# Attention on pairs of heads in the two row halves of the array, with float32r parts

### What does this kernel compute?

```python
h = unfold(x, 7, 7, stride 3, pad 3) @ W.T + b             # 16 x 720 x 128
h = h + attn(layernorm(h))                                 # rotary q, k; 8 heads of 16
# second layer, on x = layernorm(h):
scores = einsum('bqhd,bkhd->bhqk', q, k) / sqrt(16)
o = einsum('bhqk,bkhd->bqhd', softmax(scores), v) @ Wo + bo
t = layernorm(x + o) * g + b
idx, gw = argmax / max of softmax(t @ gate_W + gate_b)
out = gw * (gelu(t @ W1[idx] + b1[idx]) @ W2[idx] + b2[idx])
h = h + out
```

### Which lines change?

q and k are split into two float32r parts (a rounded one and the rest), and three products of them are stacked on 48 rows. A pair of heads shares a stack: one head on rows 0 to 49, the other on rows 64 to 113, and rows 48 and 49 of each half carry the maximum in two parts. A score or maximum step is two products, one in each row half, into two neighbouring PSUM banks; one exponential and one maximum then work on both banks (120x720). The ring has three slots of two banks. The maxima of a unit (24 now) are turned by six products for all four heads, copied once by ScalarE to a line buffer, and four DMAs bring them to the stacks. The weighted sums are made in two pieces of 180 columns, one after each pair's scores. The maxima of units are laid out anew over the steps: 19 of every 24.

```diff
-TERMS = ((0, 0), (0, 1), (1, 0), (1, 1), (0, 2), (2, 0))
+TERMS = ((0, 0), (0, 1), (1, 0))
-RING = 6
+RING = 3
+GP = GH // 2
+EVEN_STEPS, ODD_STEPS, ROWS_LAG = (0, 9), (9, 19), 1
@@ stacking by SyncE
-                    sp.dma_start(stack[i][HD * r:HD * (r + 1), :, h, :],
-                                 parts[HD * h:HD * (h + 1), qp:4 + kp:3 + kp - qp, :]).then_inc(stacked[h], 16)
+                    sp.dma_start(stack[i][row + HD * r:row + HD * (r + 1), p, :, :].bitcast(F32),
+                                 parts[HD * h:HD * (h + 1), qp:3 + kp:2 + kp - qp, :].bitcast(F32)).then_inc(stacked[p], 16)
+        def stack_maxima(sp, u):
+            sp.wait_ge(read[slot(use)], filled(use))
+            for j in range(GH):
+                row = TROWS * (j % 2) + SROWS
+                sp.dma_start(stack[i][row:row + MAX_PARTS, GP * g + j // 2, 0, :].bitcast(F32),
+                             max_line[MAX_PARTS * j:MAX_PARTS * (j + 1), :].bitcast(F32)).then_inc(rows_in, 16)
@@ maxima and scores on TensorE
-                mm(half(use)[0:KB, :], stack[i][0:SROWS, 0, h, qb * KB:(qb + 1) * KB],
-                   stack[i][0:SROWS, 1, h, cols(hf)]).then_inc(full[slot(use)], 1)
+                for r in range(2):
+                    rows = slice(TROWS * r, TROWS * r + SROWS)
+                    last = mm(both(use)[0:KB, r, :], stack[i][rows, p, 0, qb * KB:(qb + 1) * KB],
+                              stack[i][rows, p, 1, cols(hf)], tile_position=(TROWS * r, 0))
-                mm(half(use)[0:KB, :], stack[i][:, 1, h, kb * KB:(kb + 1) * KB],
-                   stack[i][:, 0, h, cols(qh)]).then_inc(full[slot(use)], 1)
+                if s == 0 and pp == 0:
+                    pe.wait_ge(rows_in, (u + 1) * ROWS_IN)
+                for r in range(2):
+                    rows = slice(TROWS * r, TROWS * r + KROWS)
+                    last = mm(both(use)[0:KB, r, :], stack[i][rows, p, 1, kb * KB:(kb + 1) * KB],
+                              stack[i][rows, p, 0, cols(qh)], tile_position=(TROWS * r, 0))
@@ turning the maxima
-                    for b in range(HB):
-                        last = mm(bank(use)[SROWS:C, b * KB:(b + 1) * KB], rmp[:, j * NB + HB * hf + b, :], minus[:],
-                                  tile_position=(0, SROWS))
+                for b in range(NB):
+                    last = mm(both(use)[0:GH * MAX_PARTS, b // HB, b % HB * KB:(b % HB + 1) * KB],
+                              rmp[:, b, :, :].rearrange("p j n -> p (j n)"), minus[:])
@@ weighted sums
-                    last = mm(BANKS["O"][32 * j:32 * (j + 1), 0, 0:HL], V[i][:, kb, GH * g + j, :],
-                              P[pair_no(u, s, j // 2) % NP][:, j % 2, :], start=(kb == 0), stop=(kb == NB - 1),
+                at = slice(PIECE * piece, PIECE * (piece + 1))
+                    last = mm(BANKS["O"][32 * j:32 * (j + 1), 0, at], V[i][:, kb, GH * g + j, :],
+                              P[pair_no(u, s, j // 2) % NP][:, j % 2, at], start=(kb == 0 and piece == 0), stop=(kb == NB - 1),
@@ order of a step on TensorE
-                    for j in range(GH):
-                        scores(u, s, j)
-                        for n in more[j:j + 1]:
-                            maxima(u + 1, n)
-                        if j == 1:
-                            chain_steps(u, s, 0)
-                    if (u, s) != (0, 0):
-                        weighted(*((u, s - 1) if s else (u - 1, STEPS - 1)))
-                    for n in more[GH:]:
-                        maxima(u + 1, n)
+                    for pp in range(GP):
+                        scores(u, s, pp)
+                        for v, n in some[pp:pp + 1]:
+                            maxima(v, n)
+                        before_step(u, s, pp)
+                        if pp == 0:
+                            chain_steps(u, s, 0)
+                    for v, n in some[GP:]:
+                        maxima(v, n)
@@ ScalarE
-                nc.scalar.activation(P[n % NP][:, j % 2, :], half(use)[0:KB, :], ACT.Exp, scale=SCALE).then_inc(read[slot(use)], 1)
+                nc.scalar.activation(P[n % NP], both(use)[0:KB], ACT.Exp, scale=SCALE).then_inc(read[slot(use)], 1)
-                    nc.scalar.activation(stack[i][SROWS:C, 0, GH * g + j, cols(hf)], half(use)[SROWS:C, :],
-                                         ACT.Copy).then_inc(read[slot(use)], 1)
+                nc.scalar.activation(halves(max_line[:, :]), both(use)[0:GH * MAX_PARTS], ACT.Copy).then_inc(read[slot(use)], 1)
@@ VectorE
-                nc.vector.tensor_reduce(rm[u % 2][:, n // 2, n % 2:n % 2 + 1], half(use)[0:KB, :], AX.X,
+                nc.vector.tensor_reduce(rm[u % 2][:, 2 * pp:2 * pp + 2, qb, hf:hf + 1], both(use)[0:KB], AX.X,
                                         ALU.max).then_inc(read[slot(use)], 1)
```

More of the change, by code:

```diff
@@ L79 @@
 BIG_TAPS = 40
-TERMS = ((0, 0), (0, 1), (1, 0), (1, 1), (0, 2), (2, 0))
-FIRST_LOW = 4
+TERMS = ((0, 0), (0, 1), (1, 0))
 SROWS = HD * len(TERMS)
-MAXROW = C - 3
-STACK_IN = 16 * len(TERMS)
-PART_STEPS = 5
+MAX_PARTS = 2
+TROWS = C // 2
+KROWS = SROWS + MAX_PARTS
+STACK_IN = 2 * 16 * len(TERMS)
+ROWS_IN = 16 * GH
+PIECE = HL // 2
 PIECES = ("q", "qp", "k", "kp", "v")
@@ L105, in first_max, with max_steps, rows_at @@
     return range(lo * MAXIMA // MAX0_TAPS, hi * MAXIMA // MAX0_TAPS)
[L108 to L115, removed]
-def next_max(u, s):
[L120 to L139, removed]
+ROWS0_AT = MAX0_AT + MAX0_TAPS + ROWS_AFTER
+EVEN_STEPS, ODD_STEPS, ROWS_LAG = (0, 9), (9, 19), 1
+def max_steps(v):
+    if v == 1:
+        return 0, 9
+    start, end = ODD_STEPS if v % 2 else EVEN_STEPS
+    base = (v - 1 - v % 2) * STEPS
+    return base + start, base + end
+def next_max(u, s):
+    at, found = u * STEPS + s, []
+    for v in range(1, UNITS):
+        start, end = max_steps(v)
+        if start <= at < end:
+            lo, hi = ((at + d - start) * MAXIMA // (end - start) for d in range(2))
+            found += [(v, n) for n in range(lo, hi)]
+    return found
+def rows_at(u, s):
+    return [v for v in range(1, UNITS) if max_steps(v)[1] - 1 + ROWS_LAG == u * STEPS + s]
 def first_chain(t):
@@ L210 @@
 POOL_AT = (
[L211 to L214, removed]
+    {"normalise.0": (2, 1), "normalise.1": (3, 0), "low.0": (6, 0), "low.1": (8, 1)},
+    {"normalise.0": (0, 0), "low.0": (2, 1), "normalise.1": (5, 1), "low.1": (8, 1)},
     {"normalise.0": (0, 1), "normalise.1": (5, 1)},
@@ L244 @@
 GATE_STEPS, HOT_STEP, SLOT_STEP, EXPERT_STEP, SPREAD_STEP = 22, 6, 15, 20, 21
-def row_uses(u, heads):
-    return [f"rows{u}.{j}.{hf}" for j in heads for hf in range(2)]
 def step_uses(u, s):
-    ahead, more = ([f"max{u + 1}.{n}" for n in some] for some in next_max(u, s))
-    rows = row_uses(*heads_in(u, s))
-    order = ahead + (rows if s == 0 else [])
-    for j in range(GH):
-        order += [f"s{u}.{s}.{j}"] + more[j:j + 1]
-    return order + more[GH:] + (rows if s else [])
+    some = [f"max{v}.{n}" for v, n in next_max(u, s)]
+    order = []
+    for pp in range(GP):
+        order += [f"s{u}.{s}.{pp}"] + some[pp:pp + 1]
+    return order + some[GP:] + [f"rows{v}" for v in rows_at(u, s)]
 def slot_uses():
@@ L267, in use @@
         if at is None:
-            at, ring = f"T{ring % RING}", ring + 1
+            at, ring = f"D{ring % RING}", ring + 1
         table[name] = (at, used.get(at, 0))
@@ L279, in slot_uses @@
             use(f"max0.{n}")
[L280 to L283, removed]
+        if t == ROWS0_AT:
+            use("rows0")
     for u in range(UNITS):
@@ L320, in before, with pair_no, unit_pairs @@
     return USES[name][1]
-def pair_no(u, s, pair):
-    return (u * STEPS + s) * 2 + pair
+def pair_no(u, s, pp):
+    return (u * STEPS + s) * GP + pp
+def unit_pairs(g):
+    return range(GP * g, GP * (g + 1))
 LOADS = {
@@ L356, in cols @@
             return slice(hf * HL, (hf + 1) * HL)
-        ring = psum("ring", [128, RING, 512])
-        BANKS = {f"T{n}": ring[:, n:n + 1, :] for n in range(RING)}
+        ring = psum("ring", [128, 2 * RING, 512])
+        BANKS = {f"D{n}": ring[:, 2 * n:2 * n + 2, :] for n in range(RING)}
+        BANKS |= {f"T{n}": ring[:, n:n + 1, :] for n in range(2 * RING)}
         BANKS |= {"O": psum("O", [128, 1, 512]), "CV": psum("CV", [128, 1, 512])}
@@ L369, in half, with both @@
             return BANKS[slot(use)][:, 0, 0:HL]
+        def both(use):
+            return BANKS[slot(use)][:, :, 0:HL]
         K = {name: sb(name, shape) for name, shape in LOADS.items()}
@@ L388, in sb_early @@
                 return early.enter_context(nc.sbuf_tensor(name, shape, dt))
-            big = sb_early("big", [C, 2 * H * L], BF16)
-            parts = sb_early("parts", [C, 6, L], BF16)
+            w_staged = sb_early("w_staged", [C, BIG_TAPS * C])
+        with ExitStack() as early:
+            def sb_early(name, shape, dt=F32):
+                return early.enter_context(nc.sbuf_tensor(name, shape, dt))
+            big = sb_early("big", [C, H // 2, 2, L], F32R)
```

(153 more changed lines are left out.)

111 lines of the change are left out of this document (45 added, 66 removed), and 7 rows, old and new, of the table ACT_AT.

### What does the profiler show before the change?

The page is one execution under the profiler, slowest core; times in us unless marked ns, Lnnn a source line. Parts: engine busy times, 40 slices in busy tenths (PEclk is TensorE's granted clock), DMA queues, the critical chain, the costliest instruction groups (busy, mean ns, idle before and its releaser), DMA issues.

```text
span 562.2 us, 10100 instructions; the slowest of 8 cores (555.5 to 562.2 us)
## 1 busy us (share of the span) xinstructions
PE 505.3 (90%) x3260; PEld 354.1 (63%) x3260; DVE 343.3 (61%) x727; ACT 301.5 (54%) x737; POOL 122.4 (22%) x251
## 2 busy tenths in 40 slices
PE   0799999999998799997999989998889978999996
PEld 0799988998654344553445534444446567989995
DVE  2858059188688495884967848776763224557542
ACT  3100011101566767888668887776676758635552
POOL 3020002201255212234123332221230212121110
PEclk9999999999999999999999999998999979979999
DMA  8945100232000235002350013340000000000000
GB/s 219 274 134 164 45 10 35 45 69 47 1 2 0 60 69 143 2 1 44 71 136 26 1 32 74 67 117 0 2 2 1 1 1 1 3 0 28 1 1 26
DMA packets 18263, 27.50 MB, mean 49 GB/s; under 512 B 5180, under 2 KB 13228, under 8 KB 18213
## 3 DMA queue, kind: packets, MB, share of 16 engines
q1 hardware_dynamic: 18213, 26.87, 18.8%
HBM read 17.27 MB, written 0.74 MB: 32 GB/s over the span
## 4 chain that ended last, share of the span: by engine, by line
PE 73%; DVE 8%; ACT 6%; issue 5%; DMA 3%; POOL 3%; SPq 1%; POOLq 0%; ACTq 0%; DVEq 0%
PE ring L559 34%; PE CV L559 30%; PE O L559 8%; DVE rm L1112 4%; ACT P L898 2%; DMA parts<-x 2%; POOL rmp L1382 1%; POOL parts L1405 1%; DMA stack_second<-parts 1%; POOL rm L1386 1%; ACT stack_second L890 1%; DVE rm L1121 0%; ACT big L890 0%; DVE xc L1073 0%; DVE sq L1075 0%
## 5 line engine op out<-in xcount | busy, mean ns | idle before, releaser
L1112 DVE TENSOR_REDUCE rm<-ring 120x1 f32<-120x360 f32 x384 | 184.1, 525 | 73.0 <-PE ring L559 69.2
L898 ACT ACTIVATE P<-ring 120x360 f32<-120x360 f32 x384 | 154.9, 476 | 49.9 <-PE ring L559 48.0
L559 PE MATMUL CV<-x_parts,wch 128*128 128x360 f32 x392 | 116.6, 365 | 19.8 <-DVE x_parts L1055 17.6
L559 PE MATMUL ring<-stack_second 96*120 96x360 bf16 (+1 forms) x384 | 97.8, 333 | 5.2 <-ACT P L898 3.4
L559 PE MATMUL ring<-big 96*120 96x360 bf16 (+1 forms) x384 | 97.4, 326 | 4.9 <-ACT P L898 2.9
L559 PEld LDWEIGHTS CV<-x_parts,wch 128*128 128x128 f32 x392 | 74.1, 195 | 23.6 <-issue 20.6
L559 PEld LDWEIGHTS ring<-stack_second 96*120 96x120 bf16 (+1 forms) x384 | 47.9, 134 | 55.1 <-issue 31.0
L559 PEld LDWEIGHTS ring<-big 96*120 96x120 bf16 (+1 forms) x384 | 48.6, 132 | 42.6 <-issue 22.0
L559 PE MATMUL CV<-x_parts,wcl 128*128 128x360 f32 x196 | 67.4, 344 | 0.0
L1382 POOL CAST rmp<-rm 120x6 bf16<-120x6 f32 x96 | 20.2, 211 | 150.7 <-DVE rm L1121 124.9
L948 ACT ACTIVATE P<-ring,b 128x120 f32<-128x120 f32 x104 | 28.9, 360 | 25.0 <-PE ring L559 22.9
(11 more groups left out here) (153 smaller groups left out, 615.0 us busy)
## 6 DMA issues: line engine op xcount, KB each, us to landing
raw<-x SPq DMA_DIRECT2D x8, 594.0 KB, 4.8
big<-parts SPq DMA_DIRECT2D x96, 45.0 KB, 2.1
stack_second<-parts SPq DMA_DIRECT2D x96, 45.0 KB, 2.1
w<-c_w SPq DMA_DIRECT2D x16, 256.0 KB, 5.6
big<-w_conv SPq DMA_DIRECT2D x5, 512.0 KB, 12.8
raw<-x SPq DMA_DIRECT2D x3, 540.0 KB, 4.2
iota<-c_iota SPq DMA_DIRECT2D x1, 731.2 KB, 10.4
out<-hc SPq DMA_DIRECT2D x2, 360.0 KB, 2.3
```

The costliest lines, as they stand in the source:

```text
L559: return nc.tensor.matmul(out_ap, lhsT, rhs, start=start, stop=stop, skip_group_check=True, **kw)
L898: nc.scalar.activation(P[n % NP][:, j % 2, :], half(use)[0:KB, :], ACT.Exp, scale=SCALE).then_inc(read[slot(use)], 1)
L1112: nc.vector.tensor_reduce(rm[u % 2][:, n // 2, n % 2:n % 2 + 1], half(use)[0:KB, :], AX.X, ALU.max).then_inc(read[slot(use)], 1)
```

### What were the times without the change?

| what | value |
|---|---|
| time, median of 3 runs | 562.33 us (561.93 to 566.93) |
| profiled execution, its own time (span) | 562.2 us, slowest of 8 cores (555.5 to 562.2) |
| TensorE products busy | 505.3 us, 90% |
| VectorE busy | 343.3 us, 61% |
| ScalarE busy | 301.5 us, 54% |
| GpSimd busy | 122.4 us, 22% |
| chain that ended last | PE 73%, DVE 8%, ACT 6%, issue 5%, DMA 3%, POOL 3% |
| VectorE reductions for the maxima | 384, 184.1 us busy |
| ScalarE exponentials of the scores | 384, 154.9 us busy |

### What happened to the run time?

The kernel now needs 16.2% more time.

| | before | after |
|---|---|---|
| time, median | 563.05 us (561.93 to 566.93, 4 runs) | 659.99 us (654.04 to 665.79, 4 runs) |
| ratio after / before | | 1.162, 95% interval 1.156 to 1.168 |
| span of the profiled execution, slowest core | 562.2 us | 652.1 us |
| mean granted TensorE clock, by core | 0.976 to 0.991 | 0.791 to 0.800 |
| TensorE busy | 505.3 us | 589.7 us |

The account below looks back on a forecast made before the run. The attention was taken to be bound by TensorE. Per step 0.36 us for pairs, 0.12 for turning maxima and 0.05 for waits, less 0.15 for weighted sums, made 0.38, 36 us in all: 527 us, 80% between 504 and 555.

Parts of the forecast that it names:

- about 2 us of DMA for the maxima come into the open: Before the attention's first step: about 2 us of DMA for the maxima no longer hidden, a cost.
- new short waits: In the attention's steps: three ring slots and weighted sums closely following the exponential bring short waits; no separate size given.
- The term of the pairs: Attention step on TensorE: four pairs replace eight products, 0.22 us a pair with its change of tiling, 0.88 us a step.
- the convolution's 0.18 us for one float32r product: Price of a 360-column float32r product in the convolution, 0.18 us, from which a pair was put at 0.22 us.
- The expected 0.36 us a step: Attention step on TensorE: saving from four pairs in place of eight score and maximum products, 0.36 us.
- 0.38: Whole expected saving per attention step in us, 36 us in all over 96 steps.
- the two pieces of the weighted sums: Attention step on TensorE: twice as many products and two more changes of tiling add 0.15 us to 0.74 us.
- the 0.72 and 0.85 expected: Attention on two banks: an exponential on ScalarE takes 0.72 us and a reduction on VectorE 0.85 us.
- The waits of TensorE for GpSimd's casts: Attention step: fewer such waits save 0.05 us a step.
- The prediction's worst case: Attention: row halves do not run together, eight products take 1.44 us a step, some 20 us more, 582 us; slower 0.12.
- the 3 us: Beside the second convolution, where maxima also lie: some 3 us saved.

### Why was the prediction wrong?

**The main cause, which the prediction did not have: the granted clock.** The forecast was 527 us (504 to 555), and the kernel takes 660 against 563 before. Every duration in its sum was one at full clock, and a loss of clock was put at nothing, without a reason. In the changed kernel the clock is at its lower level (1.2 in place of 2.4 GHz) for 260 to 275 us of each core's span, against 13 to 29 us before. A step of the attention (four pairs of score and maximum products and the weighted sums in two pieces) takes 3.28 us there and 2.15 us at full clock, so a microsecond at half clock loses 0.34 us. For the profiled core, with 253 us at half clock between the first and the last exponential, that is 87 us. Counted in whole steps it is less: those 253 us hold 58 steps, 4.37 us each, and a core at full clock took 3.11 us a step in the kernel with the DMA waits ordered away, which makes 73 us. The steps took 381 us against 300 before. The clock's loss, 73 to 87 us by these two estimates, and 12 us of waits for the stacks make up the whole slowdown of the steps, 81 us.

**What keeps the clock down, once a wait has brought it down, is that the attention's products use few of the array's rows, as row tiles.** Shown for the kernel before: with its score and maximum products placed as row tiles on 64 and 48 rows in place of 128 and 96, their number, columns, type, banks and order the same, it took 714.6 us in place of 565.4, and was at half clock for 236 to 332 us. Whether it is the rows or the change between tilings that goes with them, no run tells. For the changed kernel it is an inference, by exclusion. With the weighted sums in one piece it was still at half clock for 193 to 247 us (641.1 us). With bfloat16 in place of float32r it was for 179 to 217 us (625.4 us), and with its waits for DMA ordered away for 111 to 214 us (626.9 us). What brought the clock back fits it: in the changed kernel all 34 rises between the first fall and 455 us, on eight cores, came while four of the chain's products on 128x128 ran in a row or within 1.5 us of their end. Not settled is how much work on all rows it takes: one such product more per pair of score products did not bring the clock back (719.4 us), while with the eight per step of the kernel before it was back within 7 us. Nor were the pairs themselves tried on all rows.

**What begins a fall is a wait.** The prediction had "about 2 us of DMA for the maxima come into the open" and "new short waits". In fact TensorE stood still for 4.5 us for the maxima's DMA and for 12.2 us in three places for the stacks. Their DMAs are issued one behind another at 0.6 us each, and the last lands 3.5 us after its issue. After each that came at full clock, the clock was at half for 37 us or more, and 40 us at half clock lose 12 to 14 us by the estimates above: the wait of 4 us costs more by what follows it than by itself. Ordered away, these waits gave back 27 us, and later, shorter waits began falls in their place, on one core after waits of no more than 0.9 us.

The Trainium skill ("TensorE: Matmul & The Clock Gate", Part 1) has the clock at 1.2 or 2.4 GHz, set by how busy the engine has been, with sustained work bringing it back to the upper level. The two levels and the falls after idle time agree with the trace. The recovery does not: TensorE was busy for 5.00 of 5 us in window after window from 320 to 345 us, at a clock of 0.50. By these measurements, being busy is not enough, and how much of the array the products use counts too.

**The term of the pairs was mis-sized: 0.32 us each in place of 0.22.** At full clock four pairs take 1.27 us (0.52 and 0.75), against 1.24 us for the eight products that they replace. The step that failed was to take the convolution's 0.18 us for one float32r product and to let two row halves overlap wholly. They overlap in part: in one half of a step a pair costs 0.26 us. In the other it costs 0.37, where TensorE also waits for the exponential that frees one of three ring slots. The expected 0.36 us a step is therefore nothing. Even with the clock at full all the time the gain is small: in a stretch of 148 us at full clock (the kernel with the DMA waits ordered away, one core) a step took 2.99 us against 3.10 before, 0.11 us and not 0.38. Over 96 steps that would be 11 us and not 36, and over all of that core's steps at full clock, 3.11 us each, nothing is left of it.

The Trainium skill ("TensorEngine Tiling (Array Packing)", Theoretical Speedup) gives up to twice the speed where 64 rows suffice. Two float32r products of 0.18 us against a pair of 0.26 us make 1.4 times here, and against bfloat16 products on all rows nothing is gained.

**Right in the prediction:** the two pieces of the weighted sums cost 0.88 us at full clock, as forecast (0.74 and 0.15). ScalarE and VectorE lost 32 and 15 us of work, the exponential on two banks takes 0.77 us and the reduction 0.91, a little over the 0.72 and 0.85 expected. The waits of TensorE for GpSimd's casts, 6.4 us before, are gone, 0.07 us a step where 0.05 was expected. None of that shortened the kernel: at half clock TensorE sets the pace, and at full clock the reductions do so where maxima lie close.

**The route to a slower kernel was looked for in the wrong place.** The prediction's worst case was that the halves do not overlap, 582 us. It held all prices at full clock, and so could not reach 660. Nor did the 3 us come that were expected beside the second convolution: the first exponential starts 8.7 us later than before, of which 4.5 us are the wait for the maxima's DMA.

### What carries over to other kernels?

Before putting narrow products side by side in the array, ask what they do to the clock. This kernel held full clock with its products on all rows and lost 34% of the rate of its steps for over 250 us with them in the row halves, and a wait of 4 us was then paid for 37 us and longer. As the clock came back where four products on the whole array stood in a row, it may pay to lay such groups soon after a wait; that was not tried. Look at the granted clock next to TensorE's busy share: busy at 9 with a clock of 5 is this fault. And price a pair of row tiles from a run of such pairs, with the changes of tiling around them, rather than from the product on all rows.

### What did the runs show of the hardware?

- At a granted clock of 0.50 TensorE can be busy for 5.00 of 5 us for 25 to 75 us and stay at 0.50 (changed kernel from 320 to 345 us; kernel before with products on half the rows from 205 to 280 us). In the changed kernel all 34 rises in the attention up to 455 us came at four products on 128x128 in a row: one such group ran from 254.4 to 257.0 us, and the clock was back at 256.8. In the kernel before with products on half the rows such groups often did not suffice: one from 249.6 to 252.3 us did not, the next, from 278.6 to 281.3 us, was followed by the rise at 282.3.
- The same mix of steps holds either level: with the DMA waits ordered away one core ran at full clock from 228 to 389 us, through the steps in which another core, with the same program, was at half for 85 us (from 246 to 331 us).
- Four bfloat16 products of 360 columns in a row took 0.62 us on 96 and 128 rows and 0.75 us on 48 and 64 rows in the upper half, at full clock.
